# Low parts of x on Pool while the keys are sorted, and three sort steps a group

## What was changed

The sort shares of most groups have three steps in place of two. For groups 2 up to `STAGE` (two groups after the last share), the low part of x is computed by Pool's stream, after a wait for the vector engine's sort share of the round before and ahead of Pool's part of the normalization; the vector engine computes it for groups 0 and 1 and from `STAGE` on, with one wait at the hand-over.

```diff
-        SHARE, EARLY = 2, {-1: 6, 0: 6, 1: 3}
+        SHARE, EARLY = 3, {-1: 6, 0: 6, 1: 3}
...
+        BY_POOL = STAGE
...
+        k_share = sem("k_share")
...
             for g in range(NG + 3):      # Pool
...
+                j = g + 1
+                if 2 <= j < BY_POOL:
+                    if j == 2:
+                        pool.wait_ge(n_low, 2)
+                    if g - 1 in shares:
+
+                        pool.wait_ge(k_share, g + 1)
+                    pool.wait_ge(n_high, j + 1)
+                    pool.wait_ge(n_layer1, KD * (j - 1))
+                    pool.tensor_tensor(xtl[:, j % 2, :, :], xtt[:, j % NT, :, :], xth[:, j % 3, :, :].bitcast(F32),
+                                       ALU.subtract).then_inc(n_low, 1)
                 m = g - 3
...
                 j = g + 1                # vector engine
-                if j < NG:
+                if j < 2 or BY_POOL <= j < NG:
+                    if j == BY_POOL:
+                        dve.wait_ge(n_low, BY_POOL)
                     low_x(j)
...
                 if g in shares:
                     sort_share(g)
+                    dve.sem_inc(k_share, 1)
```

## The computation

```python
def mlp(h):
    return jax.nn.relu(h @ w1 + b1) @ w2 + b2
row, col = (edge_index[0], edge_index[1])      # src, dst
msgs = mlp(x[col])
agg = jax.ops.segment_sum(msgs, row, num_segments=x.shape[0])
x = _layernorm(x + mlp(x + agg), axis=-1)
```

## Where the time went without the edit

| | us |
|---|---|
| median of 3 runs | 1778.61 (1777.96 to 1783.06) |
| profiled execution's own time | 1778.15 |
| its span | 1776.4 |
| PE busy | 1628.3 (92%) |
| DVE (vector engine) busy | 1573.1 (89%) |
| ACT (ScalarE) busy | 1337.5 (75%) |
| Pool busy | 1195.6 (67%) |

### One profiled run, no edit

One profiled execution on the slowest core, in us unless ns is written; L12 is line 12 of the kernel. 1 busy time (PEld: TensorE's weight loads), 2 busy tenths in 40 slices (PEclk: granted clock), 3 DMA queues, 4 the chain that ended last, 5 costly groups with the idle time before them and its releaser, 6 DMA issues.

```text
span 1776.4 us, 32184 instructions
## 1 busy us (share of the span) xinstructions
PE 1628.3 (92%) x10618; PEld 1464.5 (82%) x10618; DVE 1573.1 (89%) x3634; ACT 1337.5 (75%) x2015; POOL 1195.6 (67%) x1579
## 2 busy tenths in 40 slices
PE   6999999999999999999999999999598888888883
PEld 5888888888999999999999989998488787777773
DVE  8999999988888888888888888888599988888893
ACT  5887888888888888888888888888356655555553
POOL 1332322377777777777777777777678888888886
PEclk9999999999999999999999999999799999999997
DMA  7999899999999999999999999998755555555531
GB/s 278 314 310 315 304 322 318 314 364 394 401 406 403 405 406 401 402 406 399 404 405 402 402 399 403 399 404 319 266 173 185 176 180 174 169 176 178 169 114 69
DMA packets 169534, 551.84 MB, mean 311 GB/s; under 512 B 31002, under 2 KB 31338, under 8 KB 169368
## 3 DMA queue, kind: packets, MB, share of 16 engines
q1 hardware_dynamic: 134872, 475.46, 71.0%
q0 software_dynamic: 34496, 74.32, 13.1%
HBM read 295.93 MB, written 256.64 MB: 311 GB/s over the span
## 4 chain that ended last, share of the span: by engine, by line
PE 53%; DVE 19%; POOL 14%; issue 9%; DMA 3%; ACT 1%; POOLq 0%; SPq 0%; DVEq 0%
PE out_ps L360 25%; PE hid_ps L351 24%; POOL out_dram L327 6%; PE out_ps L358 4%; DVE stats L674 4%; DVE ys L702 3%; POOL xtt L340 3%; POOL md L340 3%; DMA out_dram<-ys 2%; DVE keys L533 2%; POOL spacer L311 1%; DVE xtt L750 1%; DVE xtl L736 1%; DVE hl L756 1%; DVE mv L678 1%
## 5 line engine op out<-in xcount | busy, mean ns | idle before, releaser
L300 POOL TENSOR_SCALAR ys<-ys,rstd,shift 128x256 f32<-128x256 f32 x388 | 388.8, 1008 | 381.2 <-DVE shift L685 381.1
L360 PE MATMUL out_ps<-w2l,hh 128*128 128x256 f32 x1960 | 555.8, 284 | 0.0
L360 PE MATMUL out_ps<-w2h,hl 128*128 128x256 f32 x1960 | 555.0, 283 | 0.0
L360 PE MATMUL out_ps<-w2h,hh 128*128 128x256 f32 x1960 | 554.0, 283 | 0.0
L351 PE MATMUL hid_ps<-xth,w1h 128*128 128x512 f32 x980 | 389.6, 398 | 18.6 <-DVE xtl L593 15.7
L351 PE MATMUL hid_ps<-xth,w1l 128*128 128x512 f32 x980 | 389.8, 398 | 0.0
L351 PE MATMUL hid_ps<-xtl,w1h 128*128 128x512 f32 x980 | 389.4, 397 | 0.0
L360 PEld LDWEIGHTS out_ps<-w2h,hh 128*128 128x128 f32 x1960 | 374.4, 191 | 3.7
L360 PEld LDWEIGHTS out_ps<-w2h,hl 128*128 128x128 f32 x1960 | 374.5, 191 | 0.0
L360 PEld LDWEIGHTS out_ps<-w2l,hh 128*128 128x128 f32 x1960 | 373.6, 191 | 0.0
L674 DVE BATCH_NORM_STATS2 stats<-ys 128x6 f32<-128x256 f32 x980 | 342.5, 412 | 0.5
(11 more groups left out here) (94 smaller groups left out, 2392.9 us busy)
## 6 DMA issues: line engine op xcount, KB each, us to landing
xtt<-in_xt_dram SPq DMA_DIRECT2D x196, 512.0 KB, 10.1
messages<-ms SPq DMA_DIRECT2D x196, 512.0 KB, 8.1
xs<-in_x_dram SPq DMA_DIRECT2D x195, 512.0 KB, 7.0
out_dram<-ys SPq DMA_DIRECT2D x195, 512.0 KB, 8.7
sources<-xg SPq DMA_DIRECT2D x49, 512.0 KB, 9.3
xs<-sources SPq DMA_DIRECT2D x49, 512.0 KB, 3.6
same<-same_row SPq DMA_DIRECT2D x49, 256.0 KB, 4.0
xg<-in_x_dram,read_idx POOLq DMA_INDIRECT x196, 6.3
```

The source lines that it names most:

```text
L300: last = pool.tensor_scalar(ys[:, m % NY, j, :], ys[:, m % NY, j, :], rstd[:, m % 3, j:j + 1], shift[:, m % 3, j:j + 1], ALU.mult, ALU.add)
L360: done = nc.tensor.matmul(out_ps[:, j, :], v[:, n, k, j * P:(j + 1) * P], w[:, k, :], start=False, stop=(at == len(parts) - 1))
```

## A guess before measuring

The vector engine was taken to bound the sort stage, TensorE (6.11 us a group) after the change. Of 24.5 us lost, 12 us stay at turns; 12 us plus 2 us in first groups gain 14 us: 1765 us, range 1756 to 1774.

## Timing with the edit

The edit saved 1.5% of the run time.

The changed kernel takes 1753.49 us (median, 1752.44 to 1754.66) against 1780.41 us for the kernel before (1777.96 to 1783.06): ratio 0.9854, 95% interval 0.9841 to 0.9867, 26.9 us less. The profiled execution took 1754.66 us, its span is 1752.9 us, 23.5 us less than the span before. The direction was forecast, the size was not: 1765 us had been predicted, and the time lies 2.5 us under the range.

The account below looks back on a forecast made before the run.

Parts of the forecast that it names:

- what bounds the kernel, and where: While the sort runs, the vector engine's 6.45 us round sets the pace; it falls to about 5.75 us, under TensorE's 6.11.
- the cost of the turns: At the 14 turns of the keys in the sort stage, TensorE still stops 0.9 us each, some 12 us.
- the loss before: Before the change, the sort stage lost 0.57 us on each of 43 groups after 50 us, 24.5 us.
- the third step "wins nothing": Three steps a share end the sort 11 groups earlier; groups outside it already run at 6.11 us, so nothing more is won.
- The first groups: The first groups of the sort stage were to gain 2 us, beside 12 us in the groups after 50 us.
- Pool's side: In sort rounds, Pool's subtraction takes 2.5 to 4 us, with almost 6 us until layer 1; both Pool jobs should fit.
- The way to a slower kernel: Pool's subtraction needs 8 us, some 36 groups take 10 us, the kernel ends near 1890 us; slower had chance 0.09.

## Afterwards

### Why the prediction was too cautious

**The main cause of the gain** is that the subtraction for the low part of x left the vector engine, which had set the pace of the sort stage. With this move alone, at two sort steps a group, the kernel took 1758.9 us against 1780.4 us: 21.6 of the 26.9 us. The ordinary rounds of the sort stage fell from 6.45 to 6.1 us, TensorE's own pace, and TensorE's idle time between 50 and 200 us from 7.2 to 0.5 us. Over groups 4 to 49, 45 rounds of 0.36 us less are 16.2 us, and the rest, 4.7 us, is what the turns of the keys cost less.

**Right: what bounds the kernel, and where.** The prediction had the vector engine's round set the pace while the sort runs, and ordinary groups fall to TensorE's pace once the subtraction is gone. They did: 6.05 to 6.09 us. The vector engine's round came out closer to the bound than the 5.75 us forecast, since the subtraction stood for 1.14 us from start to start, and a new pause of 0.21 us stands behind each share, most likely from its semaphore increment; three steps just fit, and with four the rounds are 6.65 us and the kernel takes 1764.6 us.

**The step that failed: the cost of the turns.** The prediction kept 0.9 us for each of the 14 turns of the keys, 12 us in all, because with a share 0.5 us longer "its end comes hardly earlier against TensorE's layer 2". Two things in this are wrong.

- The share at a turn is mostly no longer. TensorE waits there for the last share of a phase, which has only the steps that are left of it. Counted from the loop that deals the steps out, it has as many as before at 9 of the 14 turns, more at three and fewer at two.
- Where it has as many, its end comes earlier by the whole subtraction. `ys` frees the buffer that layer 2 writes, and after it the vector engine had the subtraction still to do. The turns below have two steps in both kernels: from the start of `ys` to the end of the phase it was 5.66 us and is now 4.56 us, 1.10 us less, more than the 0.83 us that TensorE had waited.

The kernel before, first PE's timeline (the end of layer 2, the transposes), then DVE's (`ys`, and the operation that ends the phase):

```profile
241.74 0.28 PE L360 MATMUL out_ps<-w2h,hl 128*128 128x256 f32 x1
...
242.85 0.44 PE L378 MATMUL xt_ps<-ident,keys 128*128 128x128 f32 x2 [0.83 <-DVE keys L616]
```

```profile
237.13 1.21 DVE L702 TENSOR_TENSOR ys<-out_ps,xs 128x1024 f32<-128x1024 f32 x1
...
242.44 0.35 DVE L616 TENSOR_SCALAR keys<-keys,sign 128x256 f32<-128x256 f32 x1
```

The changed kernel, the same with the next layer 1 and the last share:

```profile
216.45 0.28 PE L374 MATMUL out_ps<-w2h,hl 128*128 128x256 f32 x1
216.57 0.38 PE L392 MATMUL xt_ps<-ident,keys 128*128 128x128 f32 x2
216.71 0.48 PE L365 MATMUL hid_ps<-xth,w1h 128*128 128x512 f32 x1
```

```profile
211.79 1.21 DVE L716 TENSOR_TENSOR ys<-out_ps,xs 128x1024 f32<-128x1024 f32 x1
...
214.97 1.00 DVE L547 TENSOR_TENSOR keys<-keys 128x128 f32<-128x128 f32 x4
216.00 0.35 DVE L630 TENSOR_SCALAR keys<-keys,sign 128x256 f32<-128x256 f32 x1
216.27 1.22 DVE L708 TENSOR_TENSOR hl<-hid_ps,hh 128x1024 fp32r<-128x1024 f32 x1
```

The phase is finished while layer 2 still runs, and the transposes go in without a gap. TensorE's waiting at turns fell from 9.5 us at 13 turns to 1.0 us at 14. What is left are two waits, 0.51 and 0.46 us, at the only two turns whose last share has four steps; with the same shares and the subtraction back on the vector engine those two waits are 1.35 and 1.56 us, and a turn behind a two-step share of `keys` costs 0.82 us of waiting, where it now costs none. So the move, and not the size of the shares, removed the waits. With the subtraction on Pool and four steps a share, 4.6 us of waiting came back at 6 turns. Most rounds with a turn are now about 6.48 us long, and the whole stage exceeds TensorE's pace by 6.3 us over groups 4 to 49, or 0.45 us for each of 14 turns, where 12 us had been kept. That is 5.7 us of the miss.

**Mis-sized: the loss before.** 24.5 us had been put down as the sort stage's loss; between the starts of groups 4 and 49 it was 27.2 us. The stretch has 45 rounds and not 43, and TensorE's pace is 6.09 and not 6.11 us, which makes about 2 of the 2.7 us. This is 2.7 us of the miss.

**Half right: the third step "wins nothing".** In the sort stage it costs: with the subtraction on Pool, group 48 was reached 2 us earlier with two steps than with three. By itself, with the subtraction left on the vector engine, the third step made the kernel 2.8 us slower. But the prediction took all groups outside the sort to run at 6.11 us whatever was done. They do not quite: groups 49 to 195 took 893.5 us before and 890.7 us after, and 896.5 us with the subtraction on Pool and two steps. The lists are ready 11 groups earlier, the fetches lie thinner, and the residual sum waits 0.8 us in place of 9.0 us (17.1 us with two steps on Pool) for stores between 395 and 1150 us. When the fetches alone were put back to their later place, 11.1 us of such waits came back, but only 1.4 us of time in those groups. That the fetches cause the waits is shown; how the 5.4 us between two and three steps on Pool come about in full is not. The intervals of their ratios, 0.9861 to 0.9894 and 0.9841 to 0.9867, overlap slightly.

**The first groups** were to give 2 us, a term given without a reason. From group 0 to group 4 they gave 1.1 us, and group 0 itself began 1.1 us later: Pool's first subtraction runs into the exchanges of a round that has no other work in front of them, and these take 2.70 us in place of 1.54 us. With the groups behind the sort, 2.8 us that had been put at nothing, the profiled executions account for some 9 of the 11.5 us by which 1765 us was missed; the rest is scatter between executions, as the spans differ by 23.5 us and the medians by 26.9 us.

**Pool's side was nearly right.** Both of Pool's jobs fit into the round, as forecast. 2.5 to 4 us were estimated for its subtraction, and 2.43 us were measured in the mean, just under that and twice the vector engine's 1.22 us. The Trainium skill, GPSIMD Engine Reference, section Engine selection, has GpSimd about 2 times slower for two-input element-wise work; the trace agrees, 2.43 to 1.22 us. The way to a slower kernel, 8 us for the subtraction, rested on Pool's 1.0 us for a normalization of 256 elements. Nearly half of that number goes with the vector engine's subtraction beside it: with that gone, the same instruction takes 0.56 us, and from the hand-over on, where the vector engine subtracts again, 1.01 us in the same kernel.

**What the change had to avoid.** The exchanges hardly make progress beside Pool's subtraction. Without the wait for the share's end the kernel took 1811.1 us, 57.6 us more, and a share of three exchange steps, 1.51 us by itself, took 2.87 us beside a Pool subtraction. The Trainium skill, SBUF — State Buffer, section SBUF: two separate sides, says that a VectorE operation with two SBUF inputs and a GpSimd operation that reads SBUF contend for a shared port pair, which is "an exclusive lock": whichever starts first has it for the whole instruction, and the other is blocked. The trace agrees: the exchanges, which started second, took 1.36 us more, against 1.46 us of overlap. In the changed kernel Pool works while the vector engine does `hl`, `ys` and statistics, which read at most one tensor from SBUF; `hl` and `ys` take 1.23 and 1.21 us there, as before.

### What to carry to other kernels

Where an engine paces a stage, count not only its round but also when, inside the round, it hands over what another engine waits for: work moved from ahead of that point shortens the wait as well as the round. When work goes to Pool, give it a start time at which the vector engine is reading PSUM or one SBUF tensor; the same move is 27 us of gain or 31 us of loss depending on one semaphore wait. At such a hand-over, look at the piece of work that really stands there: a phase's last share is often shorter than the others. And fill the freed time only up to the next engine's pace: the third step just fits, the fourth costs 11 us.

### What the runs showed of the hardware

A Pool instruction's time in a trace can be nearly half blocking by the vector engine: the normalization of 128x256 elements took 1.01 us beside a vector engine subtraction with two SBUF inputs and 0.56 us without one. A semaphore increment written as an instruction of its own behind a waited-for operation goes with 0.21 us of idle vector engine, against 0.04 us without it; at a round of 6 us the difference is 3%. It was read from the traces, not isolated by a run.
